# A decoder layer on one core: a scan's outputs multiplied as they lie, and both ends of a software pipeline in new orders

## The chip, the cores and the metric

The kernel runs on one core of one Trainium2 chip. The metric is device time in microseconds (us), lower is better. The core's engines run side by side, each through its own queue in order: PE (TensorE, matrix multiplies; PEld is its weight loads), DVE (VectorE), ACT (ScalarE), POOL (GpSimd), and SP, which here only issues transfers (DMA). They wait for one another through semaphores.

## The reference

For x of 8 sequences, 128 tokens and 128 channels, one layer computes, all in float32:

```python
# 1. delta-rule attention with 16 heads of 8 channels, a scan over the 128 tokens
proj = layernorm(x) @ w_qkvb + b
for t in range(128):                       # per sequence b and head h
    retrieval = S @ k[t]
    S = S + outer(sigmoid(beta[t]) * (v[t] - retrieval), k[t])
    out[t] = S @ q[t]
x = x + out @ w_out + b_out                # out put back in the order token x (16 heads * 8)
# 2. cross attention with 16 heads of 64 on 120 context rows, relative positions
attn = softmax((hq.hk + shifted(hq.head_r) + biases) / sqrt(128))
y = layernorm((attn @ hv) * sigmoid(x @ head_w) @ Wo + x); x = x + y
# 3. mixture of 8 experts, the best 2 by router logits x @ Wg, and a shared expert
x = x + sum_e w[e] * W3[e](silu(W1[e] x) * W2[e] x) + shared(x)
```

The inputs are normalised between the parts as in the reference; those three norms on the way are called the first, second and third below.

## The kernel before, in words

**The scan** (steps of DVE, lines 1078 to 1153) keeps sequence and head on the 128 partitions, partition 16b + h, and walks the 128 tokens. The states go into a ring `hist` of 35 rows. POOL makes the rated keys of 16 tokens at a time (L566) and multiplies stored states by the queries (`products`, L587); PE adds these up (`outputs`, L1479) and ACT copies them to `o_s`, laid out as partition (b, h) by channel i by token. DVE may overwrite a row of the ring only when `products` has read it: at token 110 it waits for `products(5)`, at token 94 for `products(4)` (L1130). Beside the scan PE and ACT make the keys and values of the context (`ctx_part`, L1417 and L718).

**From the scan to the second part.** `o_s` has heads on partitions, and the multiply by `w_out` wants the 128 channels of one sequence there. So PE transposes 8 blocks (L1500), ACT and DVE each copy half (L831, L1155), PE transposes 8 more (L1505), ACT and DVE copy (L833, L1157), and PE multiplies by `w_out` (L1513). DVE adds the result to `xs` (L1163), takes the statistics of the norm, and for each of two groups of four sequences PE transposes the normalised rows (L1522) and ACT copies them to `qT` (L839).

**The train** is the second part as a software pipeline, written out by hand on every engine as a loop over steps s = 0 to 21. There are 32 units k (16 heads for each group of four sequences), two to a step. A pair m is two units. In step s:

- PE projects the queries of the next pair (`hq_project`, L1532), multiplies them by the positions' table in two halves u (`positions`, L1553, tiles of 64 rows by 32 columns), makes the scores of pair s - 4 (`scores`, L1573, tiles of 64 rows by 128 columns, two heads side by side), transposes the weights of pair s - 6 (`turn`, L1593) and multiplies them by the values (`values`, L1605).
- The halves of the positions are copied by ACT (`full_out`, L859), stored to memory and fetched back skewed by SP (L469, L483), and POOL adds the mask (`mask_positions`, L643, two per pair).
- DVE adds them to the scores (`with_positions`, L1182), takes the maximum (L1189), ACT the exponentials (`exponentials`, L878, four of 120 columns for a unit), DVE the reciprocal (`denominators`, L1206), POOL the weighting (`weigh`, L655 and L658). After `turn`, DVE (L1212) or, late, ACT (L866) copies the transposed unit (`turned_out`).
- The queries of the first six pairs are copied by DVE (`queries_early`), the others by ACT (`hq_out`, L848 and L850).

Positions run to step 15, scores and softmax to step 19, values to step 21. In steps 14 to 21 the first group's second and third norm (`post`, `norm_out`, and POOL's inverse roots, L528), its router (`logits`, `route`) and the first three hidden blocks of the experts (`up`, L1639 and L1641; `gate_act`, L890; `hidden`, L1310) are set between the steps of the second group. Then come the other hidden blocks and `down` (L1656).

## Time and profile before

| | us |
|---|---|
| median of 3 runs | 315.29 (314.02 to 315.42) |
| the profiled execution, as timed | 316.19 |
| its span on the core | 314.4 |
| TensorE's mean granted clock, as a share of full | 0.973 |
| PE busy | 279.5 |
| DVE, POOL, ACT busy | 214.1, 188.9, 176.7 |

All times in the rows below are on the span's scale, us from its start. The span is one execution; the median is of three others, so only differences are carried from one to the other. A row of the timeline gives start, length, engine, line and operation, what it writes and reads, and how many merged instructions it holds; square brackets give how long the engine was idle before it and whose result ended that.

### The profile page before, as it was taken

Reading aid. Unit: us, or ns where it says so; the run is one execution under the profiler, and the core shown is the slowest. Engines: PE = TensorE matmul, PEld = TensorE weight load, DVE = VectorE, ACT = ScalarE, POOL = GpSimd, SP = SyncE. Lnnn points to the kernel's source line nnn. Section 1 sums busy time; section 2 is a strip of 40 time slices with the busy share of each in tenths; the row PEclk is TensorE's granted clock in tenths of the full one; section 3 lists DMA queues with packets and bytes.
Section 4 is the critical chain, followed back from the end, with each engine's and each line's share of the span. In section 5 each row is a group of like instructions: output and inputs, shape, how many; then the busy total and the mean of one; then the engine's idle time right before and its main releaser. Section 6 shows DMA issues by size and latency. Waiting matters only on the chain.

```text
span 314.4 us, 7206 instructions
## 1 busy us (share of the span) xinstructions
PE 279.5 (89%) x2516; PEld 191.4 (61%) x2516; DVE 214.1 (68%) x866; ACT 176.7 (56%) x519; POOL 188.9 (60%) x207
## 2 busy tenths in 40 slices
PE   2985949899999849879999999996989999999997
PEld 0874425864455734456777777885856338944496
DVE  5479999999999575575656656886773576434311
ACT  3269624478455314389988899886672544123300
POOL 3139897996983023279788777898830299028600
PEclk9999789999999978999999999999989999999999
DMA  7920000000000263867556654664100760086001
GB/s 217 296 69 1 1 1 0 4 0 0 1 0 3 65 169 118 248 221 224 166 168 189 196 166 145 191 187 119 49 28 2 219 150 0 15 240 153 0 2 33
DMA packets 28261, 31.88 MB, mean 101 GB/s; under 512 B 5632, under 2 KB 20416, under 8 KB 28224
## 3 DMA queue, kind: packets, MB, share of 16 engines
q1 hardware_dynamic: 27936, 31.34, 34.1%
q8 instruction: 20, 0.33, 0.5%
q14 instruction: 17, 0.14, 0.2%
q10 hardware_dynamic: 288, 0.07, 0.1%
HBM read 20.94 MB, written 10.45 MB: 100 GB/s over the span
## 4 chain that ended last, share of the span: by engine, by line
PE 54%; DVE 27%; ACT 10%; POOL 3%; issue 3%; DMA 1%; DVEq 0%; POOLq 0%
PE ps L1656 8%; PE ps L1605 6%; PE ps L1639 6%; ACT region L878 6%; PE ps L1641 6%; PE ps L1553 5%; DVE ps L1089 5%; PE ps L1417 5%; DVE ps L1092 5%; PE ps L1532 5%; DVE ps L1081 4%; DVE region L1098 4%; PE ps L1593 3%; PE ps L1573 3%; PE ps L1479 2%
## 5 line engine op out<-in xcount | busy, mean ns | idle before, releaser
L878 ACT ACTIVATE region<-region,nmax 128x120 f32<-128x120 f32 x128 | 48.9, 385 | 6.4 <-DVE nmax L1189 6.4
L643 POOL TENSOR_TENSOR region<-region,maskadd 128x480 f32<-128x480 f32 x32 | 42.0, 1335 | 11.9 <-DMA region<-rel_rows 11.9
L678 POOL TENSOR_TENSOR region<-region,hvo 128x512 f32<-128x512 f32 x22 | 27.4, 1272 | 15.4 <-DMA hvo<-pw_rows 12.7
L1605 PE MATMUL ps<-hvo,region 120*128 120x128 f32 x256 | 34.5, 285 | 2.4 <-DVE region L1212 2.0
L1310 DVE TENSOR_TENSOR region<-hk,ps 128x512 f32<-128x512 f32 x28 | 19.2, 685 | 25.3 <-ACT hk L890 25.3
L1605 PEld LDWEIGHTS ps<-hvo,region 120*128 120x128 f32 x256 | 31.2, 193 | 5.1 <-DVE region L1212 3.0
L658 POOL TENSOR_TENSOR region<-region,rden 128x480 f32<-128x480 f32 x32 | 32.1, 1002 | 2.5
L890 ACT ACTIVATE hk<-ps 128x512 f32<-128x512 f32 x28 | 16.7, 595 | 29.4 <-PE ps L1641 29.4
L1089 DVE TENSOR_REDUCE ps<-ps 128x8 f32<-128x96 f32 x128 | 33.1, 259 | 0.0
L1092 DVE TENSOR_TENSOR ps<-region,ps 128x80 f32<-128x80 f32 x128 | 30.7, 240 | 0.4 <-POOL region L566 0.3
L1081 DVE TENSOR_TENSOR ps<-region,ps 128x80 f32<-128x80 f32 x128 | 30.2, 236 | 0.0
L859 ACT ACTIVATE region<-ps 128x302 f32<-128x302 f32 x64 | 23.1, 413 | 12.5 <-PE ps L1553 12.5
L1417 PE MATMUL ps<-region 128*120 128x512 f32 x64 | 28.9, 597 | 1.1 <-ACT hvo L718 1.1
L1639 PE MATMUL ps<-qT,region 128*128 128x512 f32 x56 | 29.7, 613 | 0.0
L1641 PE MATMUL ps<-qT,region 128*128 128x512 f32 x56 | 29.0, 600 | 0.0
L1098 DVE TENSOR_TENSOR region<-region,ps 128x64 f32<-128x64 f32 x129 | 27.9, 216 | 0.7 <-POOL region L587 0.6
L1182 DVE TENSOR_TENSOR region<-ps,region 128x480 f32<-128x480 f32 x32 | 20.9, 652 | 10.0 <-PE ps L1573 9.5
L1553 PE MATMUL ps<-hr,region 64*32 64x151 f32 x1024 | 24.3, 298 | 3.3 <-ACT region L859 2.6
L1656 PEld LDWEIGHTS ps<-hk,region 128*128 128x128 f32 x224 | 25.4, 192 | 0.5 <-issue 0.5
L1656 PE MATMUL ps<-hk,region 128*128 128x128 f32 x224 | 25.6, 276 | 0.0
L1212 DVE COPY region<-ps 120x512 f32<-120x512 f32 x26 | 17.9, 687 | 10.3 <-PE ps L1593 10.3
L878 ACT ACTIVATION_READ_ACCUMULATOR region<-region,nmax 128x1 f32 x128 | 24.3, 189 | 0.0
(171 smaller groups left out, 543.7 us busy)
## 6 DMA issues: line engine op xcount, KB each, us to landing
rel_rows<-region SPq DMA_DIRECT2D x32, 302.0 KB, 3.3
region<-rel_rows SPq DMA_DIRECT2D x64, 120.0 KB, 2.9
hvo<-pw_rows SPq DMA_DIRECT2D x8, 256.0 KB, 5.0
region<-in_W SPq DMA_DIRECT2D x2, 512.0 KB, 4.2
hvo<-pw_rows SPq DMA_DIRECT2D x4, 224.0 KB, 4.4
hvo<-pw_rows SPq DMA_DIRECT2D x4, 192.0 KB, 4.2
hvo<-pw_rows SPq DMA_DIRECT2D x4, 160.0 KB, 4.3
xs<-in_x SPq DMA_DIRECT2D x2, 256.0 KB, 3.6
```

What stands on the lines that cost most here:

```text
L643: nc.gpsimd.tensor_tensor(rel[:, m % 3, half, :, :].rearrange("p k (j b) -> p k j b", b=2), rel[:, m % 3, half, :, :].rearrange("p k (j b) ...
L878: ins = nc.scalar.activation(pbuf[:, k % 4, b, :], pbuf[:, k % 4, b, :], ACT.Exp, bias=nmax[:, c:c + 1], accum_out=rsum[:, c:c + 1])
L1081: return nc.vector.tensor_tensor(terms[:, :, :, c0:c0 + 5], hist[:, row(t - 3), :, :].rearrange("p i (a f) -> p i a f", a=2), kxp[:, 9 * t ...
L1089: return nc.vector.tensor_reduce(err[:, t % 2, :], terms[:, :, :, c0:c0 + 6], AXY, ALU.add)
L1092: return nc.vector.tensor_tensor(terms[:, :, t % 2, 5:5 + COLS], kb[:, (t // CH) % 2, t % CH, :, :], err[:, t % 2, :].unsqueeze(2).to_broa ...
L1098: return nc.vector.tensor_tensor(hist[:, row(t), :, 0:DH], hist[:, row(t - 1), :, 0:DH], terms[:, :, t % 2, 6:6 + DH], ALU.subtract)
L1417: nc.tensor.matmul(ps[0:J, bank, :], ctxT_s[:, a, :], VO[:, h, :], start=True, stop=True).then_inc(ctxp_ps, 1)
L1553: ins = nc.tensor.matmul(ps[q * IQ:(q + 1) * IQ, full_banks(u)[k], 0:2 * REACH] .rearrange("p (r b) -> p r b", b=2)[:, :, b], hqv[r:r + 64 ...
L1605: ins = nc.tensor.matmul(ps[:, Y_BANK, bl * C:(bl + 1) * C], pT[:, k % 4, bl, :], hvo[:, g * GB + bl, q, place * C:(place + 1) * C], start ...
L1639: nc.tensor.matmul(ps[:, bank, :], W1_s[:, i, :], qT[:, g * GT:(g + 1) * GT], start=True, stop=True)
L1641: nc.tensor.matmul(ps[:, bank + 1, :], W2_s[:, i, :], qT[:, g * GT:(g + 1) * GT], start=True, stop=True).then_inc(up_ps, 1)
L1656: ins = nc.tensor.matmul(ps[:, bank, col:col + C], hid(i)[:, tok], W3_s[:, i, :], start=(i == 0), stop=(i == UNITS - 1))
```

## The change

Four things:

1. **Scan to second part.** No transposes and copies. Each of the 8 channels i is one product of 32 partitions (two sequences) at a time: `o_s[32 rows, i, :]` as weights, `w_out`'s rows for that channel as the moving side. So that two sequences don't mix, the moving side has two blocks of 128 columns, and each sequence's 16 rows hold `w_out` in one block and zeros in the other. 32 products of 32 x 128 by 256 columns go to four banks. The table `wout_s` (128 x 2048) takes the place of `Wk_s` and `WvT_s`, is zeroed by POOL while the scan runs and then filled by 8 transfers. The 8 small loads of `w_out` at the start go away. The loads of `W1` and `W2` wait for the first finished product.
2. **Beginning of the train.** DVE takes the queries of seven pairs, not six. PE's `hq_project(1)` comes behind `positions(1)`. ACT's order in steps 4 and 5: first exponentials, then the gates and the second half's positions, then the second exponentials.
3. **End of the train.** DVE's, ACT's and POOL's steps 16 to 21 are written out anew: `turned_out` for the next step comes at the end of a step; `denominators(25)` and so `weigh(25)` come ahead of the third norm and of its inverse roots; ACT does that norm behind both exponentials of step 17; the router's stages come behind the last softmax.
4. PE's `turn_z3(0)` comes behind the values of step 18, `route(0)` behind the scores of step 19.

```diff
@@ -126,12 +126,12 @@
         o_s = cut(DH, T)
         kk = cut(2, CH, DH)
         wqkvb_s = cut(4 * C)
-        wout_s = cut(C)
+        here = at[0]
         Wk_s = cut(XH * DK)
         WvT_s = cut(PAIRS, C)
+        at[0] = here
+        wout_s = cut(DH, 2, C)
         ctxT_s = cut(B, J)
-        o_tok = Wk_s.rearrange("p (b c) -> p b c", b=B)
-        oT = WvT_s.rearrange("p q c -> p (q c)")
 
         spare = hvo_s[:, GB:B, :, :].rearrange("p b q n -> p (b q n)")
...
-        OT_BANKS = (2, 3)
+        X2_BANKS = (0, 1, 4, 6)
+
+        def x2_rows(g):
+
+            first, last = X2_BANKS[2 * g], X2_BANKS[2 * g + 1]
+            return ps[:, first:last + 1:last - first, 0:2 * C]
+
+        FOLDED = [i for i, unit in enumerate(CTX_UNITS) if unit[0] == "vo"][-1] + 1
 
         NU = NG * XH
...
@@ -344,13 +341,12 @@
         HALF = PAIRS - 1 + VALUES
 
         POST_AT = {HALF + 1: (0, 1, 2), HALF + 2: (4, 6)}
-        POST_BEHIND_TURN = {HALF + 4: (7, 8, 9)}
-        NORM_AT_STEP = {HALF + 2: 0, HALF + 4: 1}
+        THIRD_NORM_AT = HALF + 4
+        SECOND_NORM_AT = HALF + 2
         Z3_AT = HALF + 4
-        ROUTE_BEHIND_TURN = {Z3_AT + 2: (0, 1), Z3_AT + 3: (2, 3, 4, 5, 6)}
-        ROUTE_STAGES_AT = {Z3_AT + 3: (7, 8, 9, 10, 11, 12)}
+        LOGITS_AT, ROUTE_AT = Z3_AT + 2, Z3_AT + 3
         GATES_AT = SCORES
-        EARLY_QUERIES = SCORES + 2
+        EARLY_QUERIES = SCORES + 3
         EARLY_UPS = {STEPS - 3: (0,), STEPS - 2: (1,), STEPS - 1: (2,)}
         UP_EARLY = 3
         POST_BESIDE = {3: (0, 1), 4: (2,), 5: (3,), 8: (7, 8), 9: (9,), 10: (10,)}
@@ -439,8 +435,6 @@
-            for i in range(DH):
-                sp.dma_start(wout_s[i * NH:(i + 1) * NH, :], w_out[i::DH, :]).then_inc(ld["wout"], 16)
...
@@ -450,9 +444,14 @@
             sp.wait_ge(kS_ps, 1)
             sp.dma_start(WrT_s, WrT).then_inc(ld["Wr"], 16)
 
+            sp.wait_ge(wout_zero, 1)
+            for b in range(B):
+                sp.dma_start(wout_s[b * NH:(b + 1) * NH, :, b % 2, :],
+                             w_out.rearrange("(h i) c -> h i c", i=DH)).then_inc(ld["wout"], 16)
+
             def load_up():
 
-                sp.wait_ge(o_ps, 1)
+                sp.wait_ge(x2_ps, 1)
                 for dst, src in ((W1_s, W1), (W2_s, W2)):
                     flat = dst.rearrange("p i c -> p (i c)")
                     by_expert = flat[:, 0:EXP * HID].rearrange("p (e n) -> p e n", e=EXP)
@@ -622,6 +621,9 @@
                 if c == 3:
                     pool.wait_ge(emb_parts, 2)
                     nc.gpsimd.tensor_tensor(emb[:, 0:T], emb[:, 0:T], emb_part, ALU.add).then_inc(emb_ready, 1)
+                if c == 6:
+                    pool.wait_ge(ctxp_ev, FOLDED)
+                    nc.gpsimd.memset(wout_s, 0.0).then_inc(wout_zero, 1)
                 if c == 5:
                     pool.wait_ge(scaled_ready, B)
@@ -662,14 +664,15 @@
             for s in range(SCORES - 1, STEPS):
                 if SCORES < s <= NP + SCORES:
                     weigh(2 * (s - SCORES - 1) + 1)
+                if s == THIRD_NORM_AT:
+                    inverse_roots(3, 0)
                 if s - (SCORES - 1) < NP:
                     for half in range(HALVES):
                         mask_positions(HALVES * (s - (SCORES - 1)) + half)
                 if SCORES <= s < NP + SCORES:
                     weigh(2 * (s - SCORES))
-                for stage in POST_AT.get(s, ()) + POST_BEHIND_TURN.get(s + 1, ()):
-                    if stage in (2, 9):
-                        inverse_roots(2 + stage // 9, 0)
+                if 2 in POST_AT.get(s, ()):
+                    inverse_roots(2, 0)
 
             def scale_hidden(g, i):
...
@@ -909,31 +907,42 @@
             nc.scalar.activation(small[:, 5:6], small[:, 1:2], ACT.Exp)
             queries_out(0)
             queries_out(1)
-            for s in range(STEPS):
-                if 1 <= s <= NP:
+            for s in range(NP):
+                if s and not SCORES < s <= VALUES:
                     full_out(HALVES * (s - 1) + 1)
                 if EARLY_QUERIES <= s + 1 < NP:
                     hq_out(s + 1)
-                if s >= NP:
-                    turned_out(2 * (s - VALUES) + 1)
-                if s in NORM_AT_STEP:
-                    norm_out(0, NORM_AT_STEP[s], z3_ready if NORM_AT_STEP[s] else y_normed)
+                if s == SECOND_NORM_AT:
+                    norm_out(0, 0, y_normed)
+                full_out(HALVES * s)
+                if s >= SCORES:
+                    exponentials(2 * (s - SCORES))
+                if s == GATES_AT:
+                    gates_out()
+                if SCORES <= s < VALUES:
+                    full_out(HALVES * s + 1)
+                if s >= SCORES:
+                    exponentials(2 * (s - SCORES) + 1)
+
+            full_out(HALVES * NP - 1)
+            turned_out(ACT_TURNS)
+            for s in range(NP, NP + SCORES):
+                following = 2 * (s + 1 - VALUES) + 1
+                exponentials(2 * (s - SCORES))
+                if s == THIRD_NORM_AT:
+                    turned_out(following)
                 if s == Z3_AT + 1:
                     z3_out(0)
-                for i in EARLY_UPS.get(s - 1, ()):
-                    gate_act(0, i)
-                if s < NP:
-                    full_out(HALVES * s)
-                if s == GATES_AT:
-                    gates_out()
-                if SCORES <= s < NP + SCORES:
-                    exponentials(2 * (s - SCORES))
-                if SCORES <= s < NP + SCORES:
-                    exponentials(2 * (s - SCORES) + 1)
-                if s == Z3_AT + 2:
-                    route_exponentials(0)
-
-            for i in EARLY_UPS[STEPS - 1]:
+                    turned_out(following)
+                exponentials(2 * (s - SCORES) + 1)
+                if s == THIRD_NORM_AT:
+                    norm_out(0, 1, z3_ready)
+                if s == NP or s == LOGITS_AT:
+                    turned_out(following)
+            route_exponentials(0)
+            gate_act(0, 0)
+            turned_out(2 * NP - 1)
+            for i in range(1, UP_EARLY):
                 gate_act(0, i)
             shares_out(0)
@@ -1151,17 +1160,12 @@
                                         q_s[:, t0:T, :].unsqueeze(2).to_broadcast([128, LAST, DH, DH]), ALU.mult))
             settle()
             nc.vector.tensor_reduce(o_s[:, :, t0:T].rearrange("p i t -> p t i"), last, AX, ALU.add).then_inc(o_tail, 1)
-            dve.wait_ge(o_ps, 1)
-            nc.vector.tensor_copy(o_half(1), out_by_token(1)).then_inc(otok_ready[1], 1)
-            dve.wait_ge(oT_ps, 2)
-            nc.vector.tensor_copy(oT[:, GT:2 * GT], ps[:, OT_BANKS[1], :]).then_inc(oT_ready[1], 1)
-
             dve.wait_ge(base_ready, 1)
             for g in range(NG):
                 b0, b1 = g * GB, (g + 1) * GB
-                dve.wait_ge(x2_ps, g + 1)
-                own(nc.vector.tensor_tensor(xs[:, b0:b1, :], xs[:, b0:b1, :],
-                                            ps[:, g, :].rearrange("p (b c) -> p b c", b=GB), ALU.add))
+                dve.wait_ge(x2_ps, 2 * g + 2)
+                two = xs[:, b0:b1, :].rearrange("p (a b) c -> p a (b c)", a=2)
+                own(nc.vector.tensor_tensor(two, two, x2_rows(g), ALU.add))
                 settle()
                 stats(xs, b0, b1)
                 if g == 0:
@@ -1325,44 +1329,62 @@
                                         ALU.add).then_inc(y_ready, 1)
 
             queries_early(0)
-            for s in range(STEPS):
+            for s in range(NP):
                 if s + 1 < EARLY_QUERIES:
                     queries_early(s + 1)
                 for i in range(2):
-                    k, turned = 2 * (s - SCORES) + i, 2 * (s - VALUES) + i
-                    if VALUES <= s < NP:
-                        turned_out(turned)
-                    elif s >= NP and i == 0:
-                        turned_out(turned)
-                    if i == 0 and SCORES < s <= NP + SCORES:
+                    k = 2 * (s - SCORES) + i
+                    if s >= VALUES:
+                        turned_out(2 * (s - VALUES) + i)
+                    if i == 0 and s > SCORES:
                         denominators(k - 1)
-                    if i == 0:
-                        for stage in POST_BEHIND_TURN.get(s, ()):
-                            post(0, stage)
-                    if i == 0 and s == Z3_AT + 2:
-                        logits(0)
-                    if i == 0:
-                        for stage in ROUTE_BEHIND_TURN.get(s, ()):
-                            route(0, stage)
-                    if i == NORM_AT_STEP.get(s):
-                        shift(0, i)
-                    if SCORES <= s < NP + SCORES:
+                    if i == 0 and s == SECOND_NORM_AT:
+                        shift(0, 0)
+                    if s >= SCORES:
                         with_positions(k)
                         maximum(k)
                 if s == GATES_AT:
                     dve.wait_ge(gate_t, 1)
                     nc.vector.tensor_scalar(gate[:, :, :], gate[:, :, :], 0.5, 0.5, ALU.mult,
                                             ALU.add).then_inc(gate_ready, 1)
-                if SCORES <= s < NP + SCORES:
+                if s >= SCORES:
                     denominators(2 * (s - SCORES))
                 if s == HALF:
                     attended(0)
                 for stage in POST_AT.get(s, ()):
                     post(0, stage)
-                for i in EARLY_UPS.get(s - 1, ()):
-                    hidden(0, i)
-                for stage in ROUTE_STAGES_AT.get(s, ()):
-                    route(0, stage)
+
+            turned_out(2 * (NP - VALUES))
+            denominators(2 * (NP - SCORES) - 1)
+            for s in range(NP, NP + SCORES):
+                k, following = 2 * (s - SCORES), 2 * (s + 1 - VALUES)
+                with_positions(k)
+                maximum(k)
+                if s > NP:
+                    denominators(k - 1)
+                if s == THIRD_NORM_AT:
+                    for stage in (7, 8, 9):
+                        post(0, stage)
+                    turned_out(following)
+                if s == LOGITS_AT:
+                    logits(0)
+                with_positions(k + 1)
+                maximum(k + 1)
+                if s == NP or s == Z3_AT + 1:
+                    turned_out(following)
+                denominators(k)
+                if s == THIRD_NORM_AT:
+                    shift(0, 1)
+                if s == LOGITS_AT:
+                    turned_out(following)
+            denominators(2 * NP - 1)
+            for stage in range(7):
+                route(0, stage)
+            hidden(0, 0)
+            turned_out(2 * NP - 2)
+            for stage in range(7, ROUTE):
+                route(0, stage)
+            hidden(0, 1)
             attended(1)
@@ -1496,25 +1518,15 @@
             outputs(NC - 1)
             pe.wait_ge(att_ev, NC)
             pe.wait_ge(o_tail, 1)
+            pe.wait_ge(ld["wout"], 16 * B)
             for i in range(DH):
-                ins = nc.tensor.transpose(ps[:, i // 4, (i % 4) * C:(i % 4 + 1) * C], o_s[:, i, :], ident[:, :])
-            ins.then_inc(o_ps, 1)
-            for g in range(NG):
-                pe.wait_ge(otok_ready[g], 1)
-            for b in range(B):
-                ins = nc.tensor.transpose(ps[:, OT_BANKS[b // GB], (b % GB) * T:(b % GB + 1) * T],
-                                          o_tok[:, b, :], ident[:, :])
-                if b % GB == GB - 1:
-                    ins.then_inc(oT_ps, 1)
-            pe.wait_ge(ld["wout"], 16 * DH)
-            for b in range(B):
-                if b % GB == 0:
-                    pe.wait_ge(oT_ready[b // GB], 1)
-                ins = nc.tensor.matmul(ps[:, b // GB, (b % GB) * C:(b % GB + 1) * C], oT[:, b * T:(b + 1) * T],
-                                       wout_s, start=True, stop=True)
-                if b % GB == GB - 1:
-                    ins.then_inc(x2_ps, 1)
-
+                for n, bank in enumerate(X2_BANKS):
+                    r = 2 * NH * n
+                    ins = nc.tensor.matmul(ps[:, bank, 0:2 * C], o_s[r:r + 2 * NH, i, :],
+                                           wout_s[r:r + 2 * NH, i, :, :].rearrange("p a c -> p (a c)"),
+                                           start=(i == 0), stop=(i == DH - 1))
+                    if i == DH - 1:
+                        ins.then_inc(x2_ps, 1)
 
             def queries(g):
@@ -1688,12 +1700,11 @@
                     turn(2 * (s - VALUES) + 1)
                 if SCORES <= s < NP + SCORES:
                     scores(s - SCORES)
-                if s == Z3_AT + 1:
-                    pe.wait_ge(hq_ev, NP - EARLY_QUERIES)
-                    turn_z3(0)
+                if s == LOGITS_AT:
+                    route(0)
                 if s < NP:
                     positions(HALVES * s)
-                if s < SCORES:
+                if 0 < s < SCORES:
                     hq_project(s + 1)
                 if VALUES <= s < NP:
                     turn(2 * (s - VALUES) + 1)
@@ -1708,8 +1719,11 @@
                         values(k)
                 if s < NP:
                     positions(HALVES * s + 1)
+                if s == 0:
+                    hq_project(1)
                 if s == Z3_AT + 1:
-                    route(0)
+                    pe.wait_ge(hq_ev, NP - EARLY_QUERIES)
+                    turn_z3(0)
                 if s < STEPS - 1:
                     for i in EARLY_UPS.get(s, ()):
                         if i == 0:
```

## Rows read from the trace of the kernel before

**Rows 1.** The page: the chain that ended last, shares by engine.
```profile
PE 54%; DVE 27%; ACT 10%; POOL 3%; issue 3%; DMA 1%; DVEq 0%; POOLq 0%
```

**Rows 2.** The stretches, columns as the first line says (us busy, instructions).
```profile
core 0: us, PE busy (x) PEld busy (x) DVE busy (x) ACT busy (x) POOL busy (x), PEclk, DMA share, GB/s
146.00:198.00 52.00, 52.00 (x863) 39.57 (x856) 33.01 (x67) 45.88 (x179) 41.07 (x50) 1.00 0.60 182
...
216.00:222.00 6.00, 4.20 (x38) 3.48 (x39) 3.21 (x8) 5.64 (x22) 5.59 (x7) 1.00 0.20 56
...
228.00:234.00 6.00, 4.50 (x28) 3.53 (x27) 4.64 (x15) 5.28 (x20) 2.39 (x4) 0.92 0.12 37
...
234.00:250.00 16.00, 16.00 (x55) 8.20 (x55) 8.40 (x26) 5.63 (x12) 1.02 (x1) 0.92 0.30 87
...
262.00:314.00 52.00, 50.10 (x288) 35.96 (x287) 19.21 (x46) 12.02 (x19) 19.83 (x16) 1.00 0.25 67
```

**Rows 3.** Timeline of the way from the scan to the second part.
```profile
105.80 1.09 PE L1500 MATMUL ps<-ident,region 128*128 128x128 f32 x8 [0.33 <-ACT region L814]
...
110.42 0.69 DVE L1163 TENSOR_TENSOR xs<-xs,ps 128x512 f32<-128x512 f32 x1 [0.85 <-PE ps L1513]
```

**Rows 4.** Timeline of PE: tiles of fewer rows, narrow and wide products.
```profile
121.59 0.74 PE L1553 MATMUL ps<-hr,region 64*32 64x151 f32 x32
...
132.16 1.16 PE L1573 MATMUL ps<-hk,region 64*128 64x120 f32 x16
...
222.28 0.96 PE L1626 MATMUL ps<-Wg_s,qT 128*128 128x8 f32 x8
...
241.37 1.02 PE L1639 MATMUL ps<-qT,region 128*128 128x512 f32 x2
```

**Rows 5.** Timeline of POOL and DVE: memsets, a plain operation, the ring.
```profile
0.72 0.11 POOL L516 MEMSET neg_half<- 128x8 f32 x1 [0.29 <-POOLq L1805]
...
0.76 0.20 POOL L517 MEMSET ones<- 128x128 f32 x1
...
27.42 2.06 POOL L574 TENSOR_SCALAR region<-region 128x736 f32<-128x736 f32 x1
...
88.60 2.66 POOL L587 TENSOR_TENSOR region<-region 128x1024 f32<-128x1024 f32 x1
...
92.91 0.22 DVE L1098 TENSOR_TENSOR region<-region,ps 128x64 f32<-128x64 f32 x1
```

**Rows 6.** PE's clock in one microsecond (columns: PE busy, PEclk, DMA share, GB/s).
```profile
119.00:120.00 1.00, 0.92 (x26) 0.50 0.00 0
```

**Rows 7.** The beginning of the train: what waits for what.
```profile
122.50 0.75 PE L1553 MATMUL ps<-hr,region 64*32 64x151 f32 x32 [0.17 <-DVE region L1197]
...
146.74 0.69 DVE L1212 COPY region<-ps 120x512 f32<-120x512 f32 x1 [0.35 <-PE ps L1593]
```

**Rows 8.** Groups of instructions from 196 to 242 us.
```profile
L878 ACT ACTIVATE region<-region,nmax 128x120 f32<-128x120 f32 x48 | 18.3, 383 | 4.5 <-DVE nmax L1189 4.5
...
L658 POOL TENSOR_TENSOR region<-region,rden 128x480 f32<-128x480 f32 x13 | 13.3, 1022 | 1.0
...
L1605 PE MATMUL ps<-hvo,region 120*128 120x128 f32 x128 | 17.7, 288 | 2.4 <-DVE region L1212 2.0
...
L1182 DVE TENSOR_TENSOR region<-ps,region 128x480 f32<-128x480 f32 x12 | 7.8, 652 | 1.2 <-PE ps L1573 1.2
```

**Rows 9.** Timeline of the end of the train, and PE behind it.
```profile
210.02 2.63 POOL L643 TENSOR_TENSOR region<-region,maskadd 128x480 f32<-128x480 f32 x2
...
214.77 1.02 POOL L528 TENSOR_TENSOR rs<-var,neg_half 128x4 f32<-128x4 f32 x1 [0.89 <-DVE var L976]
...
217.09 0.65 PE L1593 MATMUL ps<-ident,region 128*120 128x128 f32 x4 [1.85 <-POOL region L658]
...
216.08 1.65 ACT L897 ACTIVATE qn<-xs,nmr,rs 128x128 f32<-128x128 f32 x4 [2.49 <-DVE nmr L1219]
...
231.18 1.16 PE L1605 MATMUL ps<-hvo,region 120*128 120x128 f32 x8 [1.35 <-DVE region L1212]
```

13 lines of the change are left out of this document (1 added, 12 removed).

## Prediction

> **What bounds the kernel now.** I first read the chain that ended last: PE has 54% of it, DVE 27%, mostly the scan, ACT 10% [rows 1]. So no engine is the bound everywhere, and the stages must be read one by one [rows 2]. From 146 to 198 us, the train's steady part, PE is busy 52.00 of 52: nothing there is to be had by order. From 262 to 314, the experts, it is busy 50.10 of 52, so what is saved ahead of that arrives at the end. In between PE is busy only 4.20 of 6 us from 216 and 4.50 of 6 from 228: this is the end of the train, where the second group's softmax, the third norm and the router wait for one another. From 234 to 250 PE is busy throughout, but its clock is 0.92 of full. The change works at three places: the way from the scan to the train, the train's beginning, and its end. I cost each against before, then add.
>
> **1. From the scan to the train.** Before, PE starts its transposes at 105.80, and DVE's add of the product starts at 110.42 [rows 3]: 4.62 us. The second add is behind the first norm's work on DVE, so the first decides. Two rounds of transposes and four copies go; 32 products of 256 columns, each as two passes (as everywhere in float32: 8 products of a block of `scores` are the 16 records of its row), 64 passes, take their place. A pass of 512 columns costs 0.43 us (two take 1.02 with a tail of 0.16, which the next product covers), 0.84 ns a column [rows 4]. One after the other, 64 passes of 256 columns are 13.8 us. Do tiles run beside each other? `positions` has 32 passes of 151 columns on eight tiles: 4.06 us in a row, 0.74 measured. `scores` has 16 passes of 120 columns on two tiles of 64 rows: 1.61 in a row, 1.16 measured with a tail of about 0.2 [rows 4]. So four tiles should take 13.8 / 4 = 3.4, plus a tail of 0.3: the add at about 109.6, a gain of 0.8. If four tiles keep as little of their ideal as the two of `scores` (0.96 against 0.81, 1.2 times), it is 4.1 + 0.3: 110.2, a gain of 0.2. I take 0.6, since the tiles of `scores` stream only 120 columns for each load of weights and these 256.
>
> Weights are what could spoil it. A product with 8 moving columns still takes 0.96 / 8 = 0.12 us, so that is a load of 128 columns [rows 4]. In `scores` the pitch is about 0.06, half of it, so there loads of two row groups lie beside each other. That is the nearest row, and I go by it.
>
> The Trainium skill (TensorE: Matmul & The Clock Gate, LDWEIGHTS) says that a load costs its columns and not its rows, P / 1.2 ns; 64 loads of 128 columns in a row would be 6.8 us by it. Its price for one load agrees with the 0.12 of the trace; whether four groups' loads overlap it leaves open.
>
> The rest of this edit: SP's loads of W1 and W2 start about 3 us later, but are used from 227 on. The idle of PE behind the product becomes about 1 us longer. There the clock falls anyway: granted 0.50, the lower level of 1.2 GHz, from 119 to 120 [rows 6], after an idle of 3.3 us. I count nothing, and 0.4 us either way for the range.
>
> **2. The zeroed table.** POOL's memset of 2048 elements lies behind `products(4)` and ahead of `products(5)`, at which DVE's ring waits. `products(5)` ends at 88.60 + 2.66 = 91.26, DVE overwrites the row at 92.91 [rows 5]: 1.65 us of room. The two memsets of POOL are 0.11 us for 8 elements and 0.20 for 128, so 0.8 ns for each: 0.11 + 1.6 = 1.7 us. That uses up the room: 0.1 us of stall. From above: at the price of a POOL operation with reads, 2.06 us for 736 elements, it is 5.7 and a stall of 4.1; from below nothing. I take 0.1: it is the same operation. The 8 transfers behind it are issued by an SP that has nothing else, 15 us before use. The eight small loads that go from the start had no one waiting behind them: nothing.
>
> **3. The beginning of the train.** Here PE waits for DVE's copy of the queries, as at 122.50 [rows 7]; pair by pair it is projection, copy, first half. The second half fills PE's wait for the copy. Put ahead of `hq_project(1)` it delays that by its 0.67 us and fills nothing, and the fetches, the mask and the first exponentials follow. Against this stands ACT's new order: the first exponentials don't wait for the gates (0.6 us), and the copy of pair 6's queries (1.2 us) is DVE's. I followed both until the second unit's values start, where PE is full from then on. Before, DVE's copy for it starts at 146.74 [rows 7]. After, the first exponentials start 0.6 us earlier, but ACT has a half's positions between them, and DVE has two copies of queries; the second pair's exponentials end 0.2 later than before, the third's sum comes 0.1 sooner, and DVE then makes the copy at 146.2. With the 0.67 it is 146.85: a loss of 0.1. Without the 0.67 on the path it is a gain of 0.55; if ACT gains nothing, a loss of 0.7.
>
> **4. The end of the train.** Before, `weigh(25)` stands behind the inverse roots of 214.77 on POOL, so PE's transpose at 217.09 has waited 1.85 us for it. ACT has waited 2.49 us for the third norm at 216.08 while exponentials are due; later all wait for the router, and PE starts the values of step 20 at 231.18 [rows 9]. I placed the new orders by the prices of the rows: exponentials of a unit 4 x 0.383 = 1.53, `with_positions` and maximum 1.3, a weighting 1.02 + 0.25, two masks 2.63, roots 1.02, values of a unit 1.0 [rows 8, 9]. Both orders start with POOL's masks of pair 13, which end at 212.65.
>
> - POOL: weigh(24) to 213.9, weigh(25) to 215.4, roots to 216.6, masks of pair 14 to 219.2, weigh(26) to 220.4, weigh(27) to 221.9, masks of pair 15 to 224.5, weigh(28) to 225.7, weigh(29) to 227.2, weigh(30) to 229.0, weigh(31) to 230.7. POOL is nearly full to 225.7 and is what decides.
> - DVE: unit 28 from 219.2, 29 from 220.6, 30 from 224.5, logits 225.9, 31 from 226.0 to 227.3.
> - ACT: exponentials 26 at 214.1, 27 at 217.4, norm to 220.6, 28 to 222.1, z3, 29 to 224.7, 30 from 225.9, 31 to 229.0.
> - PE: first hidden block 226.3 to 228.0, transposes, copy 28 by DVE from 228.7, values 28 at 229.45.
>
> So the values of step 20 start 1.7 us earlier. From there PE has four values (3.9), two hidden blocks (3.4), four half-transposes of units 30 and 31 (1.0): 8.3 us. Before, it took from 231.18 to 241.37, 10.2 us [rows 4, 9]: the clock is at 0.92 over 6 us and over 16 us more [rows 2], 0.08 x 22 = 1.8 us lost. The fall comes behind the idle of 1.35 us at 231. In the new order PE's longest idle is 0.7 us, so I take the clock as full: the end gains 1.7 + 1.8 = 3.5 us. Behind it the hidden blocks, POOL's scaling and the second group's norm all hang on PE's blocks and move along.
>
> **Sum.** 0.6 - 0.1 - 0.1 + 3.5 = 3.9 us. The profiled execution took 316.19 (span 314.4), so one like it would take 312.3; the median of the runs is 315.29, 0.3% below it, so 311.4.
>
> **Rivals.**
>
> - *The clock still falls at the end.* For: from 216 to 222 PE will be busy some 75%, as now, and now a fall follows at 233. Against: with 4.20 of 6 us busy it stayed at 1.00 [rows 2]. It costs the 1.8: gain 2.1, 313.2.
> - *The loads of the four row groups queue up.* Then 64 passes have a pitch of 0.10 to 0.12: 6.8 us with the tail, the add at 112.6, 3 us later than forecast: 314.4. The two tiles of `scores` speak against it. This is the reading of the skill's rule (TensorE: Matmul & The Clock Gate, LDWEIGHTS) in which loads don't overlap.
> - *The memset is as slow as other POOL work.* 4 us of stall in the scan: 315.4.
> - *The end's order pays nothing,* since another queue takes over, say DVE, whose new list has the router's 20 small operations ahead of `turned_out(30)`: gain below 1.5, about 314.6.
> - *The other side: 32-row tiles don't overlap at all.* 13.8 us and the tail, the add at 119.9 against 109.8: +10.1 - 3.9, about 321.5. It decides once a pass costs more than 0.055 + 3.9 / 64 = 0.116 us. `positions`' row speaks against it.
>
> **How the numbers follow.** Forecast 0.52, clock 0.26, loads 0.05, memset 0.05, end pays nothing 0.06, no overlap 0.04, some other loss 0.02. 0.5% of 315.29 is 1.6 us, about what a measurement of this kernel can tell from no change. Forecast and most of the clock's case (a gain of 2.1, 0.7 either way) are beyond it: 0.73 faster. Loads, memset, end and the clock's rest: 0.21 the same; 0.06 slower. The forecast's own range is 310.2 to 312.6 (the product's bounds 0.2 and 0.8, the ramp's 0.6 either way, the clock's 0.4, 0.8 for the list of part 4). The range reaches down to 309.9 and up to 314.4, over the clock's case and to the loads'.
>
> **What would show it.** PE's 64 passes from 105.8 on should end by about 109.6, the add at 109.8, and all passes have form 32*128. POOL's memset takes 1.7 us, and DVE's wait for `products(5)` 0.1. The second unit's values start within 0.2 us of before, counted from the add. At the end POOL's masks of pair 14 stand behind the roots, the values of step 20 start about 2 us nearer to the masks of pair 13, no wait of PE is above 1 us, and the clock from 228 to 250 is 1.00. The prediction is wrong if the product costs over 5 us, if the memset takes over 2.5, or if PE's idle just moves to another step.

## The result and the profile after

The changed kernel takes 309.97 us (median of 8 runs, 309.42 to 311.99) against 314.24 for the kernel before in the same session (8 runs, 312.71 to 315.68): ratio 0.986, interval 0.982 to 0.989, a gain of 4.3 us. Timed again in a later session it was 309.82 (6 runs), ratio 0.984 (0.979 to 0.988). The forecast gain, 3.9 us, is a ratio of 0.988, inside the first interval and at the edge of the second, but two of its four terms were off, and they made up for one another. As a time the forecast was 311.4, with 310.2 to 312.6 as its own range; the 309.97 lies below that, and 1.0 of the 1.4 us between them is that the kernel before has a median of 314.24 over 8 runs and had 315.29 over the first 3. The profiled execution took 309.53 us, span 307.7 (before: 316.19 and 314.4).

The chain of the kernel after, shares by engine; ACT had 10% of it [rows 1] and has 4%:

```profile
PE 59%; DVE 28%; ACT 4%; issue 4%; POOL 4%; DMA 1%; DVEq 0%; POOLq 0%
```

The same stretches as in [rows 2], about 3 us earlier (columns as there):

```profile
143.00:195.00 52.00, 51.50 (x852) 39.01 (x851) 33.41 (x68) 46.02 (x179) 41.73 (x50) 1.00 0.58 175
213.00:219.00 6.00, 4.63 (x42) 3.72 (x40) 4.56 (x11) 5.13 (x20) 5.47 (x8) 1.00 0.20 54
225.00:231.00 6.00, 5.65 (x36) 4.15 (x35) 4.20 (x20) 3.90 (x11) 2.36 (x4) 1.00 0.04 16
231.00:247.00 16.00, 16.00 (x52) 7.80 (x51) 9.01 (x27) 6.95 (x14) 3.86 (x4) 1.00 0.57 145
255.00:307.00 52.00, 50.45 (x290) 36.16 (x288) 19.19 (x46) 12.02 (x19) 20.12 (x17) 1.00 0.25 67
```

The steady part and the experts are nearly as before (PE busy 51.50 and 50.45 of 52, where it was 52.00 and 50.10). Near the end of the train PE was busy 4.50 of 6 us at a clock of 0.92, and is now busy 5.65 at 1.00; in the 16 us behind it the clock is 1.00, not 0.92.

The timeline of the kernel after: the memset, the product with its loads of weights (PEld) and the add, the second unit's values, and the end of the train with the fourth hidden block's first product.

```profile
81.92 1.81 POOL L626 MEMSET region<- 128x2048 f32 x1
...
104.48 3.33 PEld L1525 LDWEIGHTS ps<-region 32*128 32x128 f32 x64 [0.49 <-ACT region L817]
104.48 3.73 PE L1525 MATMUL ps<-region 32*128 32x256 f32 x64 [0.34 <-ACT region L817]
...
108.34 0.69 DVE L1168 TENSOR_TENSOR xs<-xs,ps 128x512 f32<-128x512 f32 x1 [4.43 <-PE ps L1525]
...
144.45 1.16 PE L1617 MATMUL ps<-hvo,region 120*128 120x128 f32 x8 [0.50 <-DVE region L1216]
...
206.98 2.62 POOL L645 TENSOR_TENSOR region<-region,maskadd 128x480 f32<-128x480 f32 x2
...
212.53 0.65 PE L1605 MATMUL ps<-ident,region 128*120 128x128 f32 x4 [0.34 <-POOL region L660]
212.58 1.02 POOL L527 TENSOR_TENSOR rs<-var,neg_half 128x4 f32<-128x4 f32 x1
...
213.57 2.59 POOL L645 TENSOR_TENSOR region<-region,maskadd 128x480 f32<-128x480 f32 x2
...
226.63 2.05 PE L1617 MATMUL ps<-hvo,region 120*128 120x128 f32 x16 [0.35 <-DVE region L1216]
...
234.73 1.02 PE L1651 MATMUL ps<-qT,region 128*128 128x512 f32 x2
```

From the product's start to the add it is 3.86 us, where it was 4.62 [rows 3]. From pair 13's masks to the values of step 20 it is 226.63 - 206.98 = 19.65 us, where it was 231.18 - 210.02 = 21.16 [rows 9], and from there to the block at 234.73 it is 8.10, where it was 10.19 [rows 4, 9]. PE's wait of 1.85 us for POOL is 0.34, and no wait of PE from 200 us to the end of the train is above 0.72. The execution also came to the product 1.3 us earlier than the profiled one of before. That isn't shown to be the change's: over all profiled executions, kernels that keep the eight small loads of `w_out` come there at 103.6 to 106.0 us, those without them at 103.7 to 105.4 (the one with two memsets aside).

### The profile page after: what moved, and what is told of

Same layout as the page of the kernel before. It is cut to its first block, busy times and chain, and to the rows that moved or that the text cites. A ratio compares the mean times of both kernels' runs of the same rounds, so it can differ in the third digit from the quotient of the medians.

```text
span 307.7 us, 7265 instructions
## 1 busy us (share of the span) xinstructions
PE 274.7 (89%) x2548; PEld 188.6 (61%) x2548; DVE 212.9 (69%) x866; ACT 175.2 (57%) x515; POOL 190.4 (62%) x208
## 4 chain that ended last, share of the span: by engine, by line
PE 59%; DVE 28%; ACT 4%; issue 4%; POOL 4%; DMA 1%; DVEq 0%; POOLq 0%
PE ps L1668 8%; PE ps L1617 7%; PE ps L1651 6%; PE ps L1653 6%; PE ps L1565 5%; DVE ps L1098 5%; PE ps L1544 5%; PE ps L1439 5%; DVE ps L1101 5%; DVE ps L1090 4%; PE ps L1585 4%; PE ps L1605 4%; DVE region L1107 4%; PE ps L1501 2%; PE ps L1463 1%
## 5 line engine op out<-in xcount | busy, mean ns | idle before, releaser
L681 POOL TENSOR_TENSOR region<-region,hvo 128x512 f32<-128x512 f32 x22 | 27.4, 1277 | 15.4 <-DMA hvo<-pw_rows 12.9
L1617 PE MATMUL ps<-hvo,region 120*128 120x128 f32 x256 | 33.6, 281 | 1.0 <-DVE region L1216 0.9
L1651 PE MATMUL ps<-qT,region 128*128 128x512 f32 x56 | 28.8, 596 | 0.0
L1653 PE MATMUL ps<-qT,region 128*128 128x512 f32 x56 | 28.6, 592 | 0.0
```

The lines of the kernel that those rows point to most:

```text
L1617: ins = nc.tensor.matmul(ps[:, Y_BANK, bl * C:(bl + 1) * C], pT[:, k % 4, bl, :], hvo[:, g * GB + bl, q, place * C:(place + 1) * C], start ...
L1651: nc.tensor.matmul(ps[:, bank, :], W1_s[:, i, :], qT[:, g * GT:(g + 1) * GT], start=True, stop=True)
L1653: nc.tensor.matmul(ps[:, bank + 1, :], W2_s[:, i, :], qT[:, g * GT:(g + 1) * GT], start=True, stop=True).then_inc(up_ps, 1)
```

## Experiments

Each ratio is to the kernel before in the same session, with its 95% interval.

**The three parts, each alone on the kernel before.** First the product: the transposes and copies replaced, the table zeroed and loaded.

```
-        wout_s = cut(C)
+        wout_s = cut(DH, 2, C)
...
+                    nc.gpsimd.memset(wout_s, 0.0).then_inc(wout_zero, 1)
...
             for i in range(DH):
+                for n, bank in enumerate(X2_BANKS):
```

> The first of the four parts alone: the product of the outputs as they lie, with its table, memset and loads; all orders of the train as before. The sum of the prediction gives this part +0.6 for the product and -0.1 for the memset: 0.5 us faster than before. The two traces side by side give it 0.8 us from the last output's copy to DVE's add. Rival: they also show the scan beginning 1.3 us earlier after the change; if that comes from the eight small loads that left the start, this kernel is 2.1 us faster and its scan's last step is 1.3 us earlier; if it is chance of the execution, it is 0.5 to 0.8 faster.

Measured: 314.03 us, ratio 0.998 (0.994 to 1.002), a gain of 0.6 us that the interval doesn't part from nothing. In its profile the add is 3.86 us behind the product's start, as in the changed kernel.

The beginning of the train alone:

```
-        EARLY_QUERIES = SCORES + 2
+        EARLY_QUERIES = SCORES + 3
-                if 1 <= s <= NP:
+                if 1 <= s <= NP and not SCORES < s <= VALUES:
                     full_out(HALVES * (s - 1) + 1)
...
+                if SCORES <= s < VALUES:
+                    full_out(HALVES * s + 1)
...
-                if s < SCORES:
+                if 0 < s < SCORES:
                     hq_project(s + 1)
...
+                if s == 0:
+                    hq_project(1)
```

> The orders of the train's beginning alone: seven pairs' queries on DVE, the second projection behind the second half of the first positions, ACT's order of steps 4 and 5. The prediction has it as a loss of 0.1 us (a gain of 0.55 less the 0.67 by which the projection is late). The traces say a gain: from DVE's add to the second unit's values 37.1 us before and 36.1 after. So 0.1 slower by the prediction, up to 1.0 faster by the trace if nothing of it comes from the product's part.

Measured: 313.13 us, 0.995 (0.992 to 0.999), a gain of 1.5 us where 0.1 of loss was forecast.

The end alone, the new orders of all four engines from step `NP` on, the two edits of POOL and PE shown:

```
+                if s == THIRD_NORM_AT:
+                    inverse_roots(3, 0)
...
+                if s == LOGITS_AT:
+                    route(0)
```

> The orders of the train's end alone. Prediction: 3.5 us faster, 1.7 from the earlier values of step 20 and 1.8 from TensorE's clock that no longer falls at 233 us. Rival: the fall of the clock isn't in every execution of before (before spans 312.7 to 315.7 over its runs), then the median gains only 1.7 to 2.5 us, and the rest is in the executions that had it.

Measured: 312.40 us, 0.993 (0.989 to 0.996), a gain of 2.3 us where 3.5 was forecast. The three gains, each by its ratio, add up to 4.4 us, and the whole has 4.3, or 5.2 by its second ratio: nothing here shows that one part needs another, but each of the three is known only to about 1.2 us either way. The profiles bear it out behind the train: from the start of PE's third hidden block to the end of the span it is 76.6 us in every profile here, so what is saved ahead of that arrives.

**The projection back in its place,** in the changed kernel, and then both once more in one session.

```
-                if 0 < s < SCORES:
+                if s < SCORES:
                     hq_project(s + 1)
...
-                if s == 0:
-                    hq_project(1)
```

> The changed kernel with hq_project(1) back between the two halves of the first positions. By the prediction it is on the path with its 0.67 us, so this is 0.6 us faster than the changed kernel. Rival, from the trace after: the chain of projections is only 0.24 us later than before, counted from DVE's add, and the first masks come earlier, not later, since ACT gets both halves at once and SP issues its stores sooner; then putting it back gains nothing or loses up to 0.5 us.

Measured: 309.07 us, 0.982 (0.976 to 0.988).

> The changed kernel itself, timed in the same chip session as the two that follow. Its median was 309.97 us, ratio 0.986 to the kernel before; expected again 0.984 to 0.989. In its profile no spell at half clock between 137 and 145 us by the theory that such spells follow PE's waits of the old beginning.

> The changed kernel with hq_project(1) back between the two halves. Theory A (its 0.67 us lies on the path to the second unit's values): 0.6 to 0.9 us below the changed kernel of the same session. Theory B (the earlier 0.9 was the difference of two sessions): within 0.3 us of it.

Measured: 309.82 us (0.984, 0.979 to 0.988) and 309.55 us (0.984, 0.979 to 0.989). The medians don't part the two. Their profiled executions do, for both had their clock falls (a stretch in which PE's granted clock is at half) at the same places, near 30, 43 and 112 us. The second unit's values, first with the projection moved, then with it back; the adds were at 107.59 and 107.72:

```profile
144.69 1.16 PE L1617 MATMUL ps<-hvo,region 120*128 120x128 f32 x8 [0.71 <-DVE region L1216]
```

```profile
143.99 1.16 PE L1617 MATMUL ps<-hvo,region 120*128 120x128 f32 x8 [0.51 <-DVE region L1216]
```

From the add it is 37.10 against 36.27 us, and the spans are 308.0 and 307.3. So in this kernel the projection's 0.67 us lies on the path, by this pair of profiles. The first profiles of the two agree, 36.11 against 35.31, but their clock falls lie at different places. The version with it back is the fastest kernel here by both sessions' medians, though by less than they can settle.

The beginning alone, with the projection in place:

> The kernel before with the change's new beginning of the train alone, but hq_project(1) left between the two halves of positions. Theory A (the projection's 0.67 us lay on the path that sets the second unit's values, as in the kernel with all parts, where putting it back gave 0.9): the values of the second unit 0.7 to 1.2 us earlier, counted from the add, than in the run of the beginning as changed, ratio about 0.992 to the kernel before, 312.3 us. Theory B (the beginning gains because other executions than the profiled one lose clock there, and the place of the projection matters to nothing): as the beginning as changed, 0.995, 313.1.

Measured: 312.72 us, 0.993 (0.990 to 0.996); one of its 11 runs took 1513.08 us, and the ratio leaves it out. By the ratios that is 0.7 us better than 0.995, by the medians 0.2 worse (a gain of 1.5 against 1.7), and the intervals overlap. The trace is against theory A: the second unit's values start 37.34 us behind the add, where the two profiles of the beginning as changed have 36.93 and 36.75. PE comes to the second half of pair 5's positions 0.5 us sooner, but then waits 0.47 us for POOL and 1.28 for DVE, where the first of those two waits none and 0.96. So in this kernel, without the other parts, the projection's place isn't shown to pay. The profiled execution, 316.61 us, was also the longest of the other ten.

**What makes the beginning gain.** ACT's order alone, then the copy of pair 6's queries given back to ACT in the kernel with the projection back (`EARLY_QUERIES = SCORES + 2`), and three more profiles of kernels that had run:

> The kernel before with ACT's new order of steps 4 to 6 and of the gates alone; the copy of pair 6's queries stays ACT's and the projection where it was. Theory A (the beginning's gain comes from the first exponentials that no longer wait for the gates, 0.6 us): 0.997 of the kernel before, 314.0, and PE's waits for ACT near 141 us get shorter. Theory B (the gain comes from the 1.2 us copy that leaves ACT): no gain, 1.000, 314.9, and PE waits 1 to 2 us for ACT near 141 us as in the kernel before.

> The kernel of the run before it, with the copy of pair 6's queries back on ACT. Theory A (the beginning gains because ACT, late near 140 us, is rid of a copy of 1.2 us): 0.5 to 1.0 us above the run before it, and PE again waits 2 us for ACT near 139. Theory B (DVE is as late as ACT there, so the copy costs the same on either): within 0.3 us.

> The kernel before, one more profiled execution. Theory A (PE's waits for ACT near 140 us let the clock fall in a part of the executions, and the new beginning takes the waits away and the falls with them): two waits of 1.0 to 1.3 us near 140, and, in this execution or the next, a spell of 3.4 us at half clock that starts between 137 and 145 us. Theory B (the falls near 140 of two earlier runs came from something else in those kernels): the waits, but no spell there.

> As the run before it, another execution of the same kernel: by theory A a spell at half clock between 137 and 145 us in one or both of the two, by theory B in neither. A spell near 233 us, where the first profile of the kernel before had one, is expected in about half of the executions; if it is in both, the end's clock term of 1.8 us holds for nearly every execution.

> The beginning as changed and nothing else, one more profiled execution. Theory A: no wait of PE above 1 us between the gates and the second unit's values, and no spell at half clock between 137 and 145 us. Theory B: a spell there is as likely as in the kernel before.

ACT's order alone: 313.40 us, 0.997 (0.993 to 1.001), and PE's wait for ACT didn't get shorter: one wait of 2.33 us instead of 1.27 and 1.01. The copy on ACT: 310.96 us against 309.55, its runs spread over 308.86 to 314.05 where the other's lie from 308.74 to 312.15. Its ratio, without its two longest runs, is 0.984 (0.979 to 0.989), the same as the other's, so the times don't show a cost; the profile below is of one of those two, 313.72. The last three took 316.04, 315.28 and 312.34 us, one run each. Now PE near 140 us, for each of four executions its timeline and then its window from 136 to 146 (columns: us, PE busy, clock, DMA share, GB/s). The second profile of the kernel before:

```profile
139.34 1.24 PE L1553 MATMUL ps<-hr,region 64*32 64x151 f32 x32 [1.68 <-ACT region L859]
```

```profile
136.00:146.00 10.00, 7.39 (x92) 0.67 0.64 191
```

The third profile of the kernel before:

```profile
139.07 0.75 PE L1553 MATMUL ps<-hr,region 64*32 64x151 f32 x32 [1.27 <-ACT region L859]
140.84 0.75 PE L1553 MATMUL ps<-hr,region 64*32 64x151 f32 x32 [1.01 <-ACT region L859]
```

```profile
136.00:146.00 10.00, 7.36 (x144) 1.00 0.63 199
```

The kernel with pair 6's copy on ACT:

```profile
140.55 1.26 PE L1565 MATMUL ps<-hr,region 64*32 64x151 f32 x32 [2.54 <-ACT region L857]
```

```profile
136.00:146.00 10.00, 6.78 (x96) 0.68 0.75 223
```

The beginning alone:

```profile
138.76 0.75 PE L1555 MATMUL ps<-hr,region 64*32 64x151 f32 x32 [0.99 <-ACT region L859]
```

```profile
136.00:146.00 10.00, 8.05 (x154) 1.00 0.80 238
```

The same 32 passes take 0.75 us at full clock and 1.24 or 1.26 where it falls to 1.2 GHz. All profiled executions but the one with the row groups in a row (below), by who copies pair 6's queries; "add to values" is from DVE's add to the third unit's values:

| pair 6's copy on | longest wait of PE for ACT, 137 to 141 us | clock falls near 140 | add to values, no fall | with a fall |
|---|---|---|---|---|
| ACT (8 executions) | 1.27 to 2.54 us | 4 of 8 | 42.1 to 42.5 us | 44.5 to 46.4 us |
| DVE (8 executions) | 0.98 to 1.03 us | 0 of 8 | 40.8 to 42.8 us | none |

Without a fall the two orders are level, 42.52 and 42.12 in two profiled executions of before and 42.55, 42.38, 42.21 and 41.57 in the four with the new beginning as changed. With one the old order is 2 to 4 us late (the 46.4 is the one of 313.72 us; the other three are 44.5 to 44.9). Half of that is 1.0 to 2.0 us, and the gain measured for the beginning is 1.5.

The mean clock of the timed runs says the same, over more executions. In the session of the beginning alone, the kernel before was granted 0.968 or less in 18 of 29 runs, the beginning alone in none of 12. Where both had 0.978 they are level: 312.63 us (median of 7) and 312.65 (of 5). With the copy back on ACT it was 0.967 or less in 4 of 6 runs, with it on DVE in 1 of 6. But with the projection in place it was 0.967 in 4 of 10, at no more than 313.04 us, so not every fall is gone, nor does every one cost. A mean clock doesn't say where it fell. With 4 of 8 against 0 of 8 near 140 us, and this, the clock is very likely what the beginning gains by; which of its edits keeps the clock up was tested only by the copy, whose times don't settle it.

**Do row groups overlap?** The same 32 products with the two loops exchanged, so that the eight slots of one row group stand in a row:

```
-            for i in range(DH):
-                for n, bank in enumerate(X2_BANKS):
+            for n, bank in enumerate(X2_BANKS):
+                for i in range(DH):
```

> The changed kernel with the projection back, and the 32 products in another order: all eight slots of a row group in a row, so that neighbours lie on the same 32 rows. Theory A (passes overlap because neighbours lie on different row groups): 64 passes in a row, 13.7 us, the add 10 us later, 319 us. Theory B (a pass of 32 rows is cheap by itself, whatever its neighbour): 3.7 us again, 309 us. Theory C (groups overlap at any distance in the queue): between the two.

Measured: 323.89 us (one run), against 309.07 for the same kernel with rotating row groups, and 5 us more than theory A had. The timeline, with DVE's two adds, and then PE's windows:

```profile
105.42 19.30 PE L1525 MATMUL ps<-region 32*128 32x256 f32 x64 [0.33 <-ACT region L817]
...
114.26 0.69 DVE L1168 TENSOR_TENSOR xs<-xs,ps 128x512 f32<-128x512 f32 x1 [9.40 <-PE ps L1525]
...
124.76 0.69 DVE L1168 TENSOR_TENSOR xs<-xs,ps 128x512 f32<-128x512 f32 x1 [8.29 <-PE ps L1525]
```

```profile
105.00:109.00 4.00, 3.67 (x21) 1.00 0.00 0
109.00:114.00 5.00, 5.00 (x19) 0.54 0.72 189
114.00:125.00 11.00, 10.73 (x30) 0.50 0.29 81
```

The 64 passes take 19.30 us instead of 3.73. Some 3.9 us of it were at full clock, up to 109.35, and 15.4 at half, so it is worth 3.9 + 7.7 = 11.6 us of full clock, 0.18 a pass, not far from the 0.215 that 256 columns cost at the price of [rows 4], and three times the 0.058 of the rotating order. By this one run theory A holds: nearly all of the overlap comes from neighbours on different row groups. That the clock would fall none of the theories had.

**The ring's room,** with the memset made twice:

```
+                    nc.gpsimd.memset(wout_s, 0.0).then_inc(pool_own, 1)
+                    done[0] += 1
+                    pool.wait_ge(pool_own, done[0])
                     nc.gpsimd.memset(wout_s, 0.0).then_inc(wout_zero, 1)
```

> The changed kernel with the projection back, and POOL's memset of the 2048 elements made twice in a row. It is 1.8 us and the room ahead of the scan's ring was worked out as 1.65 us. Theory A (the room is right): DVE waits 1.8 to 2.0 us for products(5) near 91 us, and the add comes 1.8 to 2.0 us later, about 311.0 us. Theory B (the ring has more room than worked out, or POOL takes the time back before DVE needs it): no wait, 309 us.

POOL's two memsets, and DVE's step behind them:

```profile
81.92 1.80 POOL L626 MEMSET region<- 128x2048 f32 x1
83.78 1.81 POOL L629 MEMSET region<- 128x2048 f32 x1
...
93.59 0.22 DVE L1110 TENSOR_TENSOR region<-region,ps 128x64 f32<-128x64 f32 x1 [1.91 <-POOL region L586]
```

The add comes at 109.66, 1.74 us later than at 107.92 in the same kernel with one memset, in whose profile DVE has no wait above 0.05 us from 86 to 96 us. The room was 1.65 us: the first memset is nearly free, the second costs all of itself. The run took 312.93 us, more than the 311.0 expected; its clock falls for 3.4 us from 223, and its steps from the add on are otherwise as in the changed kernel.

**One edit of the end alone:** POOL makes `weigh(25)` first and the roots behind it.

```
                     weigh(2 * (s - SCORES - 1) + 1)
+                if s == HALF + 4:
+                    inverse_roots(3, 0)
...
-                for stage in POST_AT.get(s, ()) + POST_BEHIND_TURN.get(s + 1, ()):
-                    if stage in (2, 9):
-                        inverse_roots(2 + stage // 9, 0)
+                if 2 in POST_AT.get(s, ()):
+                    inverse_roots(2, 0)
```

> The kernel before with one edit of the end: POOL makes weigh(25) ahead of the third norm's inverse roots, and the roots ahead of pair 14's masks. Theory A (POOL decides the end, and the wait of 1.85 us for it near 217 is what the values of step 20 are late by): most of the end's gain, 1.2 to 1.7 us, about 313.0, ratio 0.995. Theory B (the gain needs ACT's and DVE's new orders too, since behind POOL the exponentials and the router's operations keep the values waiting): 0 to 0.5 us, about 314.4, ratio 0.999.

Measured: 316.21 us, 1.002 (0.999 to 1.006): nothing gained, perhaps 0.7 us lost. The wait of 1.85 us for POOL is gone, and others stand in its place, by the timeline and PE's windows:

```profile
215.63 1.65 ACT L898 ACTIVATE qn<-xs,nmr,rs 128x128 f32<-128x128 f32 x4 [3.97 <-DVE nmr L1220]
216.31 1.16 PE L1574 MATMUL ps<-hk,region 64*128 64x120 f32 x16 [2.42 <-DVE region L1183]
219.65 3.79 PE L1606 MATMUL ps<-hvo,region 120*128 120x128 f32 x16 [1.14 <-DVE region L1213]
```

```profile
213.00:223.00 10.00, 6.44 (x42) 0.72 0.27 71
223.00:233.00 10.00, 10.00 (x55) 0.60 0.12 34
```

ACT waits 3.97 us for the norm with the exponentials due queued behind it, PE waits 2.42 us, and its clock is at half for 13.7 us from 217 on. So POOL's order alone gains nothing: theory B. ACT's and DVE's orders without POOL's weren't run.

## Why the prediction was right or wrong

**The product (0.6 us): right.** The path is 3.86 us instead of 4.62, 0.76, which is the case of four tiles that keep their whole ideal: 3.73 us for 64 passes, 0.058 each. The tiles of `scores` [rows 4] were the right row to go by, and the loop exchange shows why. The rival in which loads queue up, the reading of the Trainium skill's rule (TensorE: Matmul & The Clock Gate, LDWEIGHTS) without overlap, would have been 6.8 us by the estimate of the prediction; the trace has 64 loads of 128 columns in the same stretch, one to a pass, 3.33 us in all, so they overlap.

**The memset (-0.1): right.** 1.81 us where 1.7 was worked out from two small memsets [rows 5], and a ring whose room is as read, by the run with two memsets.

**The beginning (-0.1): the step that failed.** The prediction put it as "With the 0.67 it is 146.85: a loss of 0.1." As a placing of instructions that holds as far as the profiles can tell. Counted from the add, the second unit's values start after 36.11 and 37.10 us in the two profiles of the changed kernel, after 36.93 and 36.75 in those of the beginning alone, and after 37.1 and 36.7 in the two of before without a fall near 140 (in the first its 16 products start at 146.54, the second 8 of them about 1 us later). A loss or gain of 0.1 is below that spread. The projection's place costs 0.8 in the changed kernel, and nothing that could be shown in the beginning alone.

What the step left out is PE's clock. It followed the engines' queues in the one execution shown, in which the clock stayed full there, and asked only when the path arrives. With pair 6's copy on ACT, PE waits 1.3 to 2.5 us for ACT there, and in 4 of 8 profiled executions the clock falls in or just behind that wait, which costs 2 to 4 us. With the copy on DVE one wait of 1.0 is left, and no fall near 140 was seen in 8. The term was 1.5 (0.5 to 2.6), not -0.1.

**The end (+3.5): the mechanism right, one term too large.** The 1.7 us from the orders measured 1.5 up to the values of step 20, and by the profiles of all kernels the orders are worth 1.9 over the whole end. From pair 15's masks, PE comes to the fourth hidden block after 17.4 us in the old order (5 of 8 executions) and 15.75 in the new (6 of 7; POOL's order alone and the row groups in a row are left aside), and the stretch ahead of the masks is 0.24 shorter. The 1.8 us for the clock were counted as if each execution of before had the fall of [rows 2], which the prediction put down to PE's idle of 1.35 us at 231. The kernel before has that idle in all three of its profiles, and the fall in two; six executions in the old order have it, and three the fall. Of all 8 executions in the old order 3 have the fall between 231 and 233, and they come 1.68 us later, 19.09; so the price was right and its frequency wasn't. In the new order one of 7 has a fall that costs as much, the one with two memsets, at 223 us, where PE had no wait above 0.75 us just before; so a long wait isn't needed for a fall. The clock's term is then about (3/8 - 1/7) x 1.68 = 0.4 us, and 1.9 + 0.4 = 2.3 is what the end alone measured. So neither the forecast nor its rival "the clock still falls" had it: falls are neither always there before nor always gone after.

**The sum.** 0.6 + 1.5 + 2.3 = 4.4 measured part by part, 4.3 in the whole; forecast 3.9. The clock's gain was credited 1.4 us too high at the end, where the profile happened to show a fall, and 1.6 us too low at the beginning, where it happened to show none. That the two misses cancel, and the sum comes out near the measured gain, is luck. Of the other rivals none came: no end that pays nothing, no slow memset, and no tiles in a row, except where the experiment put them there. What stays open is whether the 1.3 us by which the profiled execution is early at the product owes anything to the eight loads that left the start; the spread within either kind is larger.

## What to carry to other kernels

A term for PE's clock is a frequency times a price, and one profile gives only the price: look at every wait of PE as long as those behind which it fell here (1.3 to 2.5 us) as a place where it may fall, whether or not it fell in the execution shown, and take some more profiles before crediting it. Products of 32 rows ran beside each other when neighbours in the queue lay on different row groups (0.058 us a pass) and hardly otherwise (0.18 of full clock), so the loop over row groups belongs inside. Where engines' orders are interlocked, an edit to one queue alone can lose what the edits to all of them gain.

## What the runs showed of the hardware that was not expected

- The granted clock falls at one place in one execution and not in the next: in the three profiles of the kernel before it fell near 32, 45, 114 and 233 us, near 30, 44, 116 and 139, and near 31, 44, 116 and 232. PE's wait at 230 to 233 was 1.35 us in all three. The kernel's 79 runs in the experiments' sessions lie from 312.6 to 317.2 us; the median is 312.7 for the 15 granted 0.978 and 316.1 for the 13 granted 0.962.
- A fall while PE has slack costs nothing: in the product alone and in ACT's order alone the clock fell near 218 and 217 us for 3.4 us, and the stretch to pair 15's masks (69.3 us from the third unit's values) and the one behind (17.4) are as without it. The same fall at 231 to 233 costs 1.68 us.
- PE can be busy all the time and be given half its clock: with the row groups in a row it was busy 5.00 of 5 us from 109 to 114, and the clock went to 0.54 and then 0.50, and stayed there to 133 us. Why it fell isn't settled by this one run.
- POOL's memset of 2048 elements takes 1.81 us, 0.88 ns an element, where a POOL operation that reads takes 2.8 ns for each of 736 [rows 5].
